# Local attention on one Trainium2 core: the negated row maximum as the bias of eight exponentials on ScalarE, in place of a subtraction on VectorE

**Profile.** How to read it: one execution, slowest core, us unless ns; L and a number is a source line. 1 busy time by engine, 2 the same in 40 slices (tenths; PEclk the granted TensorE clock), 3 DMA queues, 4 the chain that set the end, 5 groups by cost and what they waited for, 6 DMA issues and landing times. The chain is left out here.

```text
span 1152.9 us, 20848 instructions
## 1 busy us (share of the span) xinstructions
PE 968.6 (84%) x7934; PEld 625.3 (54%) x7934; DVE 749.7 (65%) x1359; ACT 651.9 (57%) x948; POOL 351.3 (30%) x408
## 2 busy tenths in 40 slices
PE   5547888888779999999899774799887988988887
PEld 5312332332267777777678563366666544666655
DVE  3858888785042222665755676789885558998753
ACT  2404666678644434897776442867653357756431
POOL 0011332223200000013224242475770136658302
PEclk9957999999879999999999877999998999999979
DMA  4341110000400000000000003012112000121101
GB/s 147 106 114 29 31 35 24 3 2 3 151 20 1 1 1 1 1 1 1 1 1 2 0 1 97 10 29 51 36 32 78 10 1 20 29 56 34 29 1 37
DMA packets 29013, 35.29 MB, mean 31 GB/s; under 512 B 9838, under 2 KB 19182, under 8 KB 28654
## 3 DMA queue, kind: packets, MB, share of 16 engines
q1 hardware_dynamic: 26836, 29.78, 9.5%
q10 hardware_dynamic: 2080, 4.19, 1.2%
HBM read 21.58 MB, written 4.19 MB: 22 GB/s over the span
## 5 line engine op out<-in xcount | busy, mean ns | idle before, releaser
L660 ACT ACTIVATE hd_probs<-hd_ring 128x1024 f32<-128x1024 f32 (+1 forms) x192 | 148.1, 814 | 86.4 <-PE hd_ring L593 84.4
L1364 PEld LDWEIGHTS moe_ps<-early_moe_w,moe_hidden 128*128 128x128 f32 x1024 | 134.3, 191 | 60.5 <-issue 59.3
L1540 ACT ACTIVATE moe_hidden<-moe_ps,moe_b 128x512 f32<-128x512 f32 x128 | 87.6, 690 | 93.4 <-PE moe_ps L1353 93.2
L1364 PE MATMUL moe_ps<-early_moe_w,moe_hidden 128*128 128x128 f32 x1024 | 135.1, 275 | 0.0
L1353 PE MATMUL moe_ps<-moe_xT,early_moe_w 128*128 128x512 f32 x256 | 133.5, 604 | 0.0
L678 DVE TENSOR_REDUCE hd_block_max<-hd_ring 128x2 f32<-128x1024 f32 x96 | 115.9, 1219 | 15.1 <-PE hd_ring L572 8.2
L2039 POOL TENSOR_TENSOR la_turned<-la_qk,loc_turn 128x512 f32<-128x512 f32 x64 | 102.5, 1623 | 68.8 <-PE la_A L2113 64.1
L1607 DVE SCALAR_TENSOR_TENSOR all_x<-moe_ps,moe_weight,all_x 128x128 f32<-128x128 f32 x128 | 36.0, 344 | 108.7 <-PE moe_ps L1364 108.7
L572 PE MATMUL hd_ring<-att_ka,att_qa 48*128 48x512 bf16 (+3 forms) x384 | 66.4, 360 | 35.5 <-PEq L57 19.3
L542 POOL TENSOR_SCALAR_AFFINE_SELECT hd_probs<-hd_probs 128x256 f32<-128x256 f32 x128 | 50.6, 405 | 134.4 <-ACT hd_probs L660 133.1
L2047 POOL TENSOR_TENSOR la_turned<-la_turned,la_norm 128x1024 f32<-128x1024 f32 x32 | 78.7, 2459 | 28.5 <-DVE la_turned L2292 28.5
(11 more groups left out here) (344 smaller groups left out, 2163.8 us busy)
## 6 DMA issues: line engine op xcount, KB each, us to landing
la_v_before<-la_v SPq DMA_DIRECT2D x60, 130.0 KB, 2.3
att_parts<-prj_parts SPq DMA_DIRECT2D x24, 128.0 KB, 2.4
att_qa<-att_parts SPq DMA_DIRECT2D x96, 32.0 KB
early_moe_w<-L_ffn_W ACTq DMA_DIRECT2D x1, 2048.0 KB, 9.6
loc_turn<-c_local_turn SPq DMA_DIRECT2D x2, 1024.0 KB, 6.2
att_ka<-att_parts SPq DMA_DIRECT2D x16, 96.0 KB
loc_wqkv<-L_ffn_wqkv SPq DMA_DIRECT2D x6, 256.0 KB, 3.0
att_ka<-att_parts SPq DMA_DIRECT2D x16, 64.0 KB
```

The costliest lines, as they stand in the source:

```text
L660: act.activation(probs[:, n // 2 % A_PROBS, :, p, 0:w], ring[:, buf, :, 0:w], ACT.Exp).then_inc(free[buf], 1)
L1364: mm = pe.matmul(ps[:, EO + e % 2, tl * P:(tl + 1) * P], hidden[:, k % 4, tl * P:(tl + 1) * P], g.moe_w2[:, e, c, :], start=(c == 0 and tl ...
L1540: act.activation(hidden[:, k % 4, :], ps[:, k % 4, :], ACT.Gelu_apprx_tanh, bias=b1[:, e, c:c + 1]).then_inc(gelu_done[k % 4], 1)
```

**Starting point.**

| what | value |
|---|---|
| median of three runs | 1154.69 us |
| the profiled execution: time, span | 1154.68 us, 1152.9 us |
| busy over the whole span | TensorE (PE) 84%, VectorE (DVE) 65%, ScalarE (ACT) 57%, GpSimd (POOL) 30% |
| busy in 750 to 880 us, local attention of the first layer (130 us) | PE 115.61, DVE 111.60, ACT 79.87, POOL 80.61 us; granted PE clock 1.00 |
| subtraction L2303 (DVE), 128x1024 out of PSUM | 32 times, 1224 ns each |
| exponential L2236 (ACT), 128x1024 | 32 times, 1057 ns each |
| copies by ACT out of PSUM | 1024 columns 1024 ns; 512 columns 599 ns; 128 columns 278 ns |
| Gelu by ACT out of PSUM with a bias per row (L2507), 512 columns | 687 ns |
| a full step, from scores L2136 at 790.14 us to the next at 799.38 us | 9.24 us |
| a light step, from L2144 at 845.92 us to the next at 853.98 us | 8.06 us |

**Task.**

```python
def local_attention(q, k, v):
    ...
    bk, bv = (look_around(bk), look_around(bv))        # this window and the one before
    sim = jnp.einsum('bhwid,bhwjd->bhwij', bq, bk)     # 64 queries x 128 keys
    mask = (i < j) | (i > j + WINDOW) | (j == -1)
    sim = jnp.where(mask, -jnp.finfo(sim.dtype).max, sim)
    attn = jax.nn.softmax(sim, axis=-1)
    out = jnp.einsum('bhwij,bhwjd->bhwid', attn, bv)
```

**Modification.** VectorE no longer subtracts. Behind the maxima it multiplies the 8 values of each row by -1 in place, and signals that. ScalarE reads the scores directly out of PSUM, once for each head: eight exponentials of 128x128, each with that head's negated maximum as its bias per row, each writing its part of `probs`. TensorE waits for all eight before it turns them. The wait that kept `probs` from being overwritten too early moves from VectorE to ScalarE, and VectorE waits for the exponentials of the previous chunk before it overwrites `top`. ScalarE's list keeps its order: copy of the values, exponentials, copies of queries and keys, copy of the turned output, copy of the turned probabilities. VectorE's list loses one entry and otherwise keeps its order.

```diff
                 def turn_probs(b, c):
-                    pe.wait_ge(exp_done[b], c + 1)
+                    pe.wait_ge(exp_done[b], D_HEADS * (c + 1))
...
                 def exponents(b, c):
-                    act.wait_ge(less_max[b], c + 1)
-                    act.activation(probs[b][:], probs[b][:], ACT.Exp).then_inc(exp_done[b], 1)
+                    act.wait_ge(top_ready[b], c + 1)
+                    act.wait_ge(pT_ready[b], c)
+                    for h in range(D_HEADS):
+                        act.activation(probs[b][:, h, :], S[b][:, h // 4, (h % 4) * P:(h % 4 + 1) * P], ACT.Exp,
+                                       bias=top[b][:, h, :]).then_inc(exp_done[b], 1)
...
                 def maxima(b, c):
                     dve.wait_ge(s_ready[b], c + 1)
+                    dve.wait_ge(exp_done[b], D_HEADS * c)
                     step(dve.tensor_reduce(top[b][:], score_sum(b), AX.X, ALU.max))
-
-                def less_maxima(b, c):
-                    dve.wait_ge(pT_ready[b], c)
-                    dve.tensor_tensor(probs[b][:], score_sum(b), top[b][:].broadcast_to([P, D_HEADS, P]),
-                                      ALU.subtract).then_inc(less_max[b], 1)
+                    dve.tensor_scalar(top[b][:], top[b][:], -1.0, None, ALU.mult).then_inc(top_ready[b], 1)
...
                 for i in STEPS_TO_END:
                     at(maxima, i - 9)
-                    at(less_maxima, i - 9)
```

More of the change, by code:

```diff
@@ L1969, in local_attention @@
         s_ready = each("s_ready")
-        less_max = each("less_max")
+        top_ready = each("top_ready")
         exp_done = each("exp_done")
```

**After the run.** Change in run time: +1.4%.

The changed kernel takes 1171.04 us, the median of four runs (1167.53 to 1173.28), against 1154.72 us before: a ratio of 1.0138 with a 95% interval of 1.0112 to 1.0165, so 16.3 us slower. The profiled execution took 1167.53 us (span 1165.8 us), the fastest of the four, so the trace shows 12.9 us of the growth. By the page, VectorE's busy time fell from 749.7 to 691.3 us, ScalarE's rose from 651.9 to 684.2 us, and TensorE kept its 84%.

The account below looks back on a forecast made before the run. The prediction took a new loop of ScalarE and TensorE to bound the local attention's steps. Some 4 us from units with table loads and about -1 us from ordinary steps made +3 us: 1157.5 us, range 1148 to 1167.

Parts of the forecast that it names:

- The sign: Whole kernel: slower, by +3 us; chance 0.48 for slower by over 0.2%, 0.2 for within 0.2%.
- The price of a unit with a table load: Four units of each layer: the 1.28 us load and all eight exponentials in series, 0.5 to 0.9 us more each.
- some 4: Total growth in us forecast for the units with a table load, four in each layer.
- 28 steps at -0.1 to +0.2 us: Local attention: change forecast for each step, VectorE's gain being nearly all paid back by ScalarE and TensorE.
- about -1: Total change in us forecast for the ordinary steps of the local attention.
- The load at unit 0 of a layer: Among four units per layer whose table load stands ahead of the exponential, forecast at 0.5 to 0.9 us more each.
- The length of eight exponentials: ScalarE's eight small exponentials of a unit: 2.15 to 2.4 us against 1.06 us for the single one.
- The ordinary steps: Local attention, loop of ScalarE and TensorE: 8.0 to 8.2 us in light steps, 9.2 to 9.5 us in full ones.
- the gain of 1 us: VectorE, each unit: 1.22 us less work and a negation of about 0.2 us, so 1.0 us less.
- The rival of 1146 us: Small exponentials 0.2 us apart shorten ScalarE's loop by 0.4 us a step: about 1146 us; faster by over 0.2% given 0.32.

**Why the prediction was wrong.**

The prediction gave +3 us, 1157.5 us within 1148 to 1167. The kernel took 1171.04 us, 16.3 us more than before. The sign was the forecast one; the forecast growth was under a fifth of the measured one.

A unit is one chunk of one sequence, 16 in each of the two layers; a step is the time from one unit to the next.

- **The cause of the loss.** ScalarE switches to the table for Exp ahead of the softmax of units 4, 8 and 10 in each of the two layers. The 1.28 us load now lies in series with 2.17 us of exponentials, and TensorE sits idle for 1.97 us in each. With the square root left out, so that these six loads fall away, the changed kernel took 1157.86 us and the one before 1152.96 us: 11.4 of the 16.3 us hang on the loads. With the idle time filled, so that the clock stays up, each of the six steps still has 1.42 us more than an ordinary one (10.59 against 9.17, 9.48 against 8.06), 8.5 us together.
- **The price of a unit with a table load was the step that failed.** The prediction put it at 0.5 to 0.9 us, some 4 us in all for eight loads, and TensorE's clock at nothing, without a reason. Two things were wrong. The load lay in series in full: 1.42 us in each of six units, 8.5 us. And behind the 1.97 us of idle time the granted clock went to about half, 1.2 GHz, in five of the six units; in unit 10 of the first layer scores and weighing took 3.66 us against 2.12. With the idle time filled by eight matmuls that nobody reads, the same stretch took 2.12 us at a granted clock of 1.00, and the kernel took 1166.5 us, 4.5 us less; in the traces the steps concerned became 6.9 us shorter (1.67 + 1.02 + 0.88 + 0.65 in the first layer, 1.68 + 1.01 in the second). 8.5 and 6.9 us make 15.4 us, which is the whole growth of the two stretches of softmax.
- **Why the load counted in full.** The subtraction had covered it: in unit 10 before, load and exponential ended at 837.74 us and TensorE came at 838.07. The prediction saw that the cover goes, but still gave each unit some slack. There was none: in an ordinary light step TensorE already waits 0.55 us for the exponentials, so all that is put ahead of them delays it. In unit 10 they start 1.91 us behind the start of the copy of the values, against 0.49 us without a load.
- **The sum did not follow from its terms.** Eight times 0.5 to 0.9 us is 4.0 to 7.2 us, and 28 steps at -0.1 to +0.2 us are -2.8 to +5.6 us; "some 4" and "about -1" are not their middles. The middles would have given some +7 us, still less than half of what was measured.
- **The load at unit 0 of a layer was counted like the others, but its step varies.** In the trace of the changed kernel this step took 9.19 and 8.69 us against 9.36 and 8.07 before, so it hardly paid. In the run without the square root, where this load stays, it took 10.13 and 9.96 us at a granted clock of 0.83. Those 2.2 us more are part of why the medians lose 11.4 us with the six loads, and not the 15.4 us that the trace shows in their steps.
- **The length of eight exponentials was right.** Forecast 2.15 to 2.4 us from four copies in 1.26 us, measured 2.17 us. The Trainium skill, "ScalarE: Activation LUTs", section "What ACT_TABLE_LOAD costs", says that a pointer operand such as this bias adds about 93 ns to an activation; the trace agrees, with a median of 387 ns for each biased exponential against 294 ns for the unbiased one of the kernel that only cut it into eight. The two differ in their source as well, PSUM and SBUF.
- **The ordinary steps: lengths right, the gain of 1 us not there.** Forecast 9.2 to 9.5 and 8.0 to 8.2 us; measured 9.17 and 8.06, against 9.4 (the mean of the seven full steps) and 8.05 before. What VectorE (1.22 us less for each unit, 0.17 us more for the negation) and GpSimd (sines 2.52 in place of 3.51 us) gave was taken by TensorE's wait of 0.55 us for the exponentials and 0.46 us for the output's copy. Some steps of the kernel before had been shorter than these two lengths (8.23 us at unit 1, 6.94 us behind the last full step, 6.87 us near the end), and the changed one takes 9.17, 8.06 and 8.01 us there; the prediction had not looked at them. They cancel what the other full steps gain: in the traces all ordinary steps together come out even within 0.2 us.
- **The rival of 1146 us** wanted small exponentials 0.2 us apart with VectorE free. That spacing came only without bias and from SBUF (1.71 us for eight), with the subtraction kept, and there the kernel took 1164.53 us. No run has both.

What stays open: of the 4.9 us between the two kernels without the square root the stretches from first to last maxima hold 1.5 us in the traces (127.37 and 127.20 against 126.54 twice), more than all of it in the first step of each layer; the other parts differ by 0.6 to 1.2 us each and were not traced to a cause. The median of the changed kernel lies 3.5 us above its profiled run; its four runs had mean granted clocks of 0.928, 0.926, 0.922 and 0.927 at 1167.53, 1170.66, 1173.28 and 1171.42 us. That fits a clock that falls in more units in some runs than in others, but only the first has a trace.

**What to carry to other kernels.**

A slow operation can be the cover of something that the page charges to another engine: before taking it away, list what ran beside it in every kind of step, rare ones with a table load included, and ask what lies in series then. When a chain grows so that TensorE idles for about 2 us, price its clock too: here the slower work behind such gaps cost 6.9 us, where the longer gaps themselves cost 8.5. Cutting one exponential into eight took ScalarE's time from 1.06 to 1.71 us, and to 2.17 us with the bias and PSUM as the source; a longer chain in front of TensorE took back all that the relief of two other engines gave.

**What the runs showed of the hardware.**

- An idle gap of 1.97 us was enough for the granted clock to fall to its lower level in five of six cases, and once it was not. The length of the gap does not settle it: at unit 7 of each layer the kernel before has TensorE idle for 1.90 us, and with or without the square root that makes four cases in the traces; in three the scores behind it took 1.10 us, and in one 1.99 us. Gaps of 1.44 us in the changed kernel, at unit 1, left the step at a granted clock of 1.00. TensorE's timeline, first of the kernel before, then of the same kernel without the square root:

```profile
813.85 0.66 PE L2162 MATMUL la_S<-all_ident,la_o 128*128 128x128 f32 x4 [1.90 <-DVE la_o L2312]
816.17 1.10 PE L2136 MATMUL la_S<-la_keys,la_queries 64*64 64x128 f32 x32
...
1030.51 0.66 PE L2162 MATMUL la_S<-all_ident,la_o 128*128 128x128 f32 x4 [1.90 <-DVE la_o L2312]
1033.24 1.99 PE L2136 MATMUL la_S<-la_keys,la_queries 64*64 64x128 f32 x32
```

- The Trainium skill, "TensorE: Matmul & The Clock Gate", section "HAM oscillation — how this bites in real kernels", tells of the same pattern with waits for DMA: a wait throttles TensorE and the next tile starts cold. The run with the gap filled agrees, with the clock at 1.00 in place of 0.54.
- In the light steps shown, VectorE's addition for the rotation (128x1024, out of SBUF) took 2.2 us while GpSimd's sines ran, and 1.22 us when it ran ahead of them; the sines took 3.51 and 2.52 us. VectorE's busy time fell by 58.4 us, where the 32 subtractions were only 39.2 us and the negations added 6.1: the rest came from this, as the rotation's two operations went from 110.8 to 82.1 us.
- Biased exponentials out of PSUM followed each other every 0.25 us ((2.17 - 0.39) / 7), unbiased ones out of SBUF every 0.20 us ((1.71 - 0.29) / 7), and the kernel before's four copies out of SBUF with a scale per row every 0.29 us ((1.26 - 0.39) / 3). What the bias alone costs in a row is not shown, as the source differs too.
